# A DLRM/CIN tower on one core: which engine fills the first clique's moving blocks of the third and fourth tile

### Which function is being tuned?

```python
e = jnp.stack([tbl_0[ids[:, 0]], ..., tbl_25[ids[:, 25]]], axis=1)      # 512 x 26 x 32
def _cin_layer(x_prev, x0, W, b):
    return jnp.einsum('bik,bjk,hij->bhk', x_prev, x0, W) + b[None, :, None]
x1 = _cin_layer(e, e, W1, b1)          # 512 x 128 x 32
x2 = _cin_layer(x1, e, W2, b2)         # 512 x 128 x 32
z = jnp.sum(jnp.concatenate([x1, x2], axis=1), axis=-1)                 # 512 x 256
h = jnp.concatenate([z, dense_ctx], axis=1)                             # 512 x 272
h = jnp.maximum(h @ W_top1 + b_top1, 0.0)
h = jnp.maximum(h @ W_top2 + b_top2, 0.0)
y = h @ W_top3
```

### What does the change do?

For t = 2 and 3, VectorE's four mask products of clique 0 are left out. Instead ScalarE, after the last moment copies of tile t, copies clique 0's values of tile t + 1 for each of the four quads into that quad's own columns: 32 partitions and 32 x 13 values a copy. The zeros beside them stay from the mask products of t = 0 and 1 in the same buffers. The last copy raises `s_diag[0]` by four at once. Clique 1's blocks stay mask products.

```diff
@@ block.scalar
+            def place_fields(t):
+                act.wait_ge(s_fieldsT, 3 * t + 1)
+                for q in range(QUADS):
+                    ps = slice(q * K, (q + 1) * K)
+                    last = nc.scalar.copy(diag[ps, t % 2, :, COL[0]:COL[0] + C, q], feat[ps, t % 2, 0, :, LIN:ROWS])
+                last.then_inc(s_diag[0], CHUNKS)
@@ end of each tile's ScalarE work
                 for c in range(2):
                     copy_ones(t, c)
+                if 1 <= t < LAST:
+                    place_fields(t + 1)
@@ features_of(t), VectorE
                 for g in range(CHUNKS):
-                    diag_of(t, 0, g)
+                    if t < 2:
+                        diag_of(t, 0, g)
                     products_of(t, 0, g)
```

### Where does the old version spend its time?

How to read it: one execution, slowest core, us unless ns; L and a number is a source line. 1 busy time by engine, 2 the same in 40 slices (tenths; PEclk the granted TensorE clock), 3 DMA queues, 4 the chain that set the end, 5 groups by cost and what they waited for, 6 DMA issues and landing times.

```text
span 161.4 us, 3358 instructions
## 1 busy us (share of the span) xinstructions
PE 153.0 (95%) x1324; PEld 143.0 (89%) x1324; DVE 89.0 (55%) x276; ACT 72.4 (45%) x162; POOL 93.1 (58%) x95
## 2 busy tenths in 40 slices
PE   6779999899999999699999999999999999999994
PEld 5669986359999999589999999999999999999992
DVE  5994378997988999992069069002934920000000
ACT  3557522333368927023579003357900345790022
POOL 4778777787878777787777778777772000000000
PEclk9999999999999999999999999999999999999999
DMA  5969311001001111000111100110110000000000
GB/s 115 393 118 266 87 14 14 10 8 19 11 12 16 14 14 16 12 12 12 17 12 12 16 12 12 15 14 12 12 16 8 0 4 0 0 4 0 0 0 1
DMA packets 6362, 5.38 MB, mean 33 GB/s; under 512 B 3398, under 2 KB 5818, under 8 KB 6220
## 3 DMA queue, kind: packets, MB, share of 16 engines
q1 hardware_dynamic: 3532, 3.74, 7.8%
q0 software_dynamic: 2816, 1.45, 7.0%
HBM read 5.18 MB, written 0.00 MB: 32 GB/s over the span
## 4 chain that ended last, share of the span: by engine, by line
PE 73%; DVE 21%; issue 2%; DMA 1%; ACT 0%; DVEq 0%
PE ring_ps L820 29%; PE z_ps L847 19%; PE h_ps L889 5%; DVE stack L687 5%; DVE coef L660 4%; PE h_ps L901 3%; DVE mom L508 3%; PE ring_ps L733 3%; PE h_ps L884 3%; DVE feat L604 3%; PE z_ps L764 2%; PE h_ps L749 2%; DVE diag L590 2%; DVE feat L565 2%; PE ring_ps L798 1%
## 5 line engine op out<-in xcount | busy, mean ns | idle before, releaser
L329 POOL DMA_INDIRECT rows_sb<-in_tbl_dram,ids_sb x88 | 92.3, 1048 | 28.1 <-issue 26.5
L820 PE MATMUL ring_ps<-diag,feat 128*109 128x108 f32 x512 | 51.6, 260 | 1.7 <-DVE diag L590 1.7
L820 PEld LDWEIGHTS ring_ps<-diag,feat 128*109 128x109 f32 x512 | 50.4, 176 | 2.5 <-issue 2.5
L604 DVE TENSOR_TENSOR feat<-feat 128x728 f32<-128x728 f32 x32 | 28.3, 911 | 0.4
L346 ACT COPY mom<-ring_ps 109x448 f32<-109x448 f32 x32 | 17.0, 532 | 22.4 <-PE ring_ps L820 22.2
L847 PE MATMUL z_ps<-mom,coef_x 91*128 91x128 f32 x208 | 23.9, 276 | 0.0
L565 DVE STREAM_TRANSPOSE feat<-rows_sb 128x416 f32<-128x416 f32 (+2 forms) x12 | 7.3, 643 | 29.8 <-DMA rows_sb<-in_tbl_dram,ids_sb 29.7
L847 PEld LDWEIGHTS z_ps<-mom,coef_x 91*128 91x128 f32 x208 | 23.5, 192 | 0.0
L590 DVE TENSOR_TENSOR diag<-feat,mask 128x416 f32<-128x416 f32 x32 | 17.8, 587 | 0.1
L347 ACT COPY mom<-ring_ps 64x416 f32<-64x416 f32 x32 | 15.9, 498 | 0.2
L369 ACT ACTIVATE z_sb<-z_ps,bias_z 128x128 f32<-128x128 f32 x8 | 2.9, 367 | 25.5 <-PE z_ps L847 25.4
(11 more groups left out here) (104 smaller groups left out, 146.4 us busy)
## 6 DMA issues: line engine op xcount, KB each, us to landing
feat<-in_L_rec_W_dram SPq DMA_DIRECT2D x1, 1664.0 KB, 6.9
rows_sb<-in_tbl_dram,ids_sb POOLq DMA_INDIRECT x88, 2.4
wt<-in_W_top_dram SPq DMA_DIRECT2D x2, 512.0 KB
diag<-in_tbl_dram SPq DMA_DIRECT2D x4, 125.0 KB
w_sb<-in_L_rec_W_dram SPq DMA_DIRECT2D x1, 338.0 KB
ids_sb<-in_ids_dram SPq DMA_DIRECT2D x1, 52.0 KB, 2.2
bias_in<-in_L_rec_b_dram SPq DMA_DIRECT2D x2, 0.5 KB
dense_sb<-in_dense_ctx_dram SPq DMA_DIRECT2D x1, 32.0 KB, 10.0
```

The source lines that it names most:

```text
L329: nc.gpsimd.indirect_dma_start(rows_sb[:, t, f * K:(f + 1) * K], None, tables[f], bass.IndirectOffsetOnAxis(ap=ids_sb[:, t, f:f + 1], axis ...
L604: nc.vector.tensor_tensor(dst, one.unsqueeze(2).to_broadcast([P, CHUNK, ND, C]), two, ALU.mult).then_inc(s_pairs[c], 1)
L820: last = nc.tensor.matmul(into[0:ROWS, b, 0:COLS * QUADS], feat[:, t % 2, c, s, 0:ROWS], diag[:, t % 2, s].rearrange("p l q -> p (l q)"), ...
```

### How fast was the old version?

| what | value |
|---|---|
| median of 3 runs | 163.6 us (163.4 to 164.24) |
| the profiled execution, its own time | 163.24 us |
| span of the profiled execution | 161.4 us |
| TensorE matmul busy | 153.0 us (95%) |
| VectorE busy | 89.0 us (55%) |
| ScalarE busy | 72.4 us (45%) |
| GpSimd busy | 93.1 us (58%) |
| granted TensorE clock, mean | 1.00 of full speed |

### What did the forecast say?

The prediction took TensorE to bound the kernel where the change acts. VectorE's saved 4.2 us and ScalarE's added copies both lay off the path, so the sum was zero: 163.6 us, no measurable change, range 163.1 to 164.2 us.

### What happened to the run time?

| | before | after |
|---|---|---|
| median | 163.61 us (163.17 to 164.24, 20 runs) | 164.21 us (163.64 to 164.88, 20 runs) |
| the profiled execution, its own time | 163.24 us | 164.21 us |
| span of the profiled execution | 161.4 us | 162.4 us |
| TensorE matmul busy | 153.0 us | 153.1 us |
| VectorE busy | 89.0 us | 85.4 us |

What follows compares the result with a forecast made beforehand.

Steps and rivals of the forecast that it cites:

- TensorE alone sets the end where the change acts: From 75 us on the chain of waits is TensorE almost without a gap; fourth tile's first group starts at 125.12 us, no idle.
- None of it lies on the path: Four mask products removed in each of two tiles give VectorE about 4.2 us back, none of which shortens the run.
- saved products only lengthen VectorE's second wait: Fourth tile: VectorE waits 11.07 us for rows before clique 0, 4.77 us before clique 1; savings between lengthen the latter.
- ScalarE's copies cost nothing on the path: Four added copies, about 2.0 us a batch, fit ScalarE's 4.89 us wait, ending 5.7 us before TensorE needs them.
- The strongest way to end slower: Fourth tile's first clique 1 block: rows 1 us later, or double-length copies delaying z sums' eviction, cost about 1 us: 164.6 us.
- The chance of 0.07: Chance given to the whole kernel ending slower by over 0.5%; within 0.5% had 0.88, faster by over 0.5% had 0.05.

### Why was the prediction wrong?

The main cause of the measured 0.6 us is this: without the mask products between them, VectorE's pair products run back to back and hold GpSimd's gathers. The fourth tile's last rows landed 1.00 us later (124.40 against 123.40 us). TensorE was itself 0.35 us late since the start of that run and had only about 0.10 us of room, so the rows made it start that tile's first moment group another 0.56 us later. With products of the same shape as the mask products put back into a scratch tile and ScalarE's copies kept, the kernel took 163.43 us (0.9995 of before). With the changed kernel as it is, but one of the fourth tile's last nine gathers left out, the gathers were as long as in the kernel after, yet TensorE did not idle and the kernel took 163.49 us (0.9993): the loss goes by the late rows.

- **TensorE alone sets the end where the change acts: right as a reading of before, but with too little room.** TensorE ran without a gap, yet the fourth tile's first clique 1 block was done only about 0.2 us before its use, and 0.11 us of that is the step from the block to TensorE. The prediction saw the 0.2 us and put it into its way to end slower.
- **"None of it lies on the path", because saved products only lengthen VectorE's second wait: this is the step that failed.** It took the rows' landing as independent of VectorE. VectorE's wait did grow, from 4.77 to 7.27 us, but 1.00 us of that is the rows themselves being later, 0.49 us of it arising beside the fourth tile's products, where two gathers took 1.35 us each and before four had taken 1.01 to 1.03 us (a gather that nothing holds takes 0.94 us). Removing the mask products without adding any ScalarE copy already gave TensorE's idle piece (0.57 us), and 163.97 us (1.0018 of before, 1.0001 to 1.0035).
- **ScalarE's copies cost nothing on the path: right, with a wrong size.** A batch was estimated at 2.0 us from a PSUM eviction of the same length and took 3.85 us, 0.95 us a copy. It still ended 1.01 us before ScalarE's next work was ready. What makes a copy from SBUF into every fourth value slower than the eviction was not tried. The Trainium skill, "SBUF — State Buffer", Door 1, has SBUF work in 16-byte lines with a penalty for each access that goes to a new one. These copies write one 4-byte value in each 16 bytes; no run here shows whether that is the reason.
- **The strongest way to end slower, rows that land 1 us later or copies of twice the length, at about 1 us: right in its first half, but with nothing that would make the rows late.** The rows did land 1.00 us later. It cost 0.56 us and not 1, since 0.35 us of it TensorE was late as well and 0.10 us was room; the prediction's own 0.2 us of room would have made it 0.8 us. The copies did take nearly twice the length, and it cost nothing: 3.85 us, as twice 2.0 us would have, still fit into the 4.89 us for which ScalarE had waited there. The chance of 0.07 stood for a loss of over 0.5%; the measured loss is 0.36%.
- **163.6 us in 163.1 to 164.2: the measured 164.21 us lies just outside.** The change is within 0.5% of before, as was held likeliest, but the interval of the ratio, 1.0023 to 1.0049, leaves out no change. The hit on 0.5% is no merit of the sum, which had nothing on the path; the loss is only small.

What stays open is how much of the 0.6 us the third tile adds, as it was not run alone. Of the 0.65 us by which the last gather fell back after the start of the run, 0.16 us arose beside the third tile's products and 0.49 us beside the fourth's; with the mask products taken out and no copies added it was 0.29 and 0.56 us.

### What carries over to other kernels?

Work that is taken off an engine with time to spare still changes what that engine's neighbours meet: look at which other engine's instructions change length beside it, here the gathers from 1.02 to 1.35 us. Before calling a landing time fixed, ask what paces the queue that brings it, and how much room the consumer has; 0.2 us, of which half was the step from one engine to the other, is no room. Where gathers run beside long VectorE products, shorter instructions can be better than fewer: in the changed kernel, halves of the products cost VectorE 0.26 us more in the fourth tile and brought the lost 0.6 us back (163.26 us).

### What did the runs show of the hardware?

A gather on GpSimd that began while a VectorE pair product was running waited for the end of that product, and then took 0.81 us more. VectorE's pair products of the fourth tile's clique 0 in the kernel before (timeline; the mask products between them left out):

```profile
113.74 0.90 DVE L604 TENSOR_TENSOR feat<-feat 128x728 f32<-128x728 f32 x1
...
115.07 0.91 DVE L604 TENSOR_TENSOR feat<-feat 128x728 f32<-128x728 f32 x1
...
116.39 0.91 DVE L604 TENSOR_TENSOR feat<-feat 128x728 f32<-128x728 f32 x1
...
117.72 0.91 DVE L604 TENSOR_TENSOR feat<-feat 128x728 f32<-128x728 f32 x1
```

They end at 114.64, 115.98, 117.30 and 118.63 us (start plus duration), and the gathers beside them at 115.45, 116.79, 118.11 and 119.44 us: 0.81 us later each time. After, the last product ends at 117.14 us (113.72 + 3.42) and the gather at 117.95 us, again 0.81 us. So the steps of the gathers go by VectorE's: a mask product and a pair product make 1.33 us, two pair products about 1.66 us, three half products about 1.35 us. Before, the two engines had fallen into one rhythm in which each gather lost only 0.07 to 0.09 us; after, two gathers lost 0.41 us each.

A mask product holds a gather in the same way. In the kernel before, beside the third tile's first mask product (VectorE, then GpSimd):

```profile
83.37 0.58 DVE L590 TENSOR_TENSOR diag<-feat,mask 128x416 f32<-128x416 f32 x1
```

```profile
83.43 1.35 POOL L329 DMA_INDIRECT rows_sb<-in_tbl_dram,ids_sb  x1 [0.30 <-issue]
```

The mask product ended at 83.95 us and the gather at 84.78 us; it lost 0.41 us too. So mask products do not simply let gathers by. What counts is when VectorE's instructions end: with a mask product between two pair products, the one that held a gather was over after a loss of 0.07 to 0.09 us, without it after 0.41 us.

The Trainium skill, "SBUF — State Buffer", section "Who interferes with whom", says that a VectorE instruction with two SBUF inputs contends with a GpSimd instruction that reads SBUF. The Trainium skill, same page, section "SBUF: two separate sides", says that whichever of the two starts first has the shared ports for its whole instruction, and that the other is blocked. The traces agree in one order, a gather that begins behind a product, with the 0.81 us above. In the other order they do not show it: in the kernel after, a gather began at 113.70 us and took 0.94 us, and the pair product that began at 113.72 us took 0.93 us, hardly more than the usual 0.91 us. Whether it is a read of the gather that is held, and which, was not measured.
